# Attention and mixture of experts on one core: issues moved in the prologue and in the blocks, the last sums laid over 128 partitions

## The chip, the cores and the metric

One core of a Trainium2 chip runs the whole program. The time is device microseconds of one execution; the table gives the median of several runs, and the time and span of the one that was profiled.

## The reference

32 sequences of 100 tokens, width 128, attend to a context of 1444 rows each with 16 heads of 8; then each token goes to the best 2 of 8 experts.

```python
x = x + attention(layernorm(x), ctx, ctx, mask, W_q, W_k, W_v, W_o)
#   scores = q k^T / sqrt(8), clipped to +-50; exp; divided by the sum over 1444 keys; times v; W_o
x = x + moe(layernorm(x), gate_w, w1, w2)
#   top 2 of softmax(x gate_w), shares made to sum to 1; each expert: gelu(x w1) w2, 128 -> 512 -> 128
```

All is float32.

## The kernel before

The program is written by hand: each engine has its own instruction stream, and semaphores order them. TensorE (PE), VectorE (DVE), ScalarE (ACT), GpSimd (POOL) and SP, which only issues DMAs, are blocks of one function. ScalarE and GpSimd issue DMAs too, each in the order of its own stream, so an issue stands in front of the arithmetic that follows it there.

**Prologue.** Weights, x and the contexts of elements 0 and 1 are loaded. VectorE takes the moments of x in groups of four elements (`moments_of`), GpSimd turns variances into 1/deviation (`invert_deviations`, L632), VectorE normalizes the first groups (`first_norm`, L1179 to L1184), TensorE turns and projects them to queries (`turn_tokens`, `project_q`) and the first context to keys (`first_key`, L852). Queries and keys are split into a high and a low part, which SP and ScalarE spread over the partitions by DMAs: `q_rep`, then `q_stack` (L531, L542, L1033) and `k_stack` in three thirds (`stack_third`, L504). The two `q_stack` buffers were set to zero by GpSimd at L641. Before its first attention block ScalarE issues the last 16 elements of x (L1044, 800 KB on 100 partitions).

**Blocks.** For each of the 32 elements b, `attend` on TensorE, ScalarE and VectorE walks through 20 chunks of two or three score units: TensorE multiplies `k_stack` with `q_stack` (L816), ScalarE takes the exponential from PSUM (L1058), VectorE clips it (L1214), TensorE weighs the values (L828), some chunks later by `HALF_AT`. Score chunk c+1 waits until the exponential of chunk c-1 is done. Elements 0 and 1 are written out, 2 to 29 are a loop of two elements, 30 and 31 are written out again. Between the chunks lies the preparation of the next element and the end of the one before (`STEPS`, `STEP_AT`): the key projections of the next element at chunks 7, 14 and 14 (L747), values at 12, 17 and 19 (L756), the output projection of the element before at chunk 9, gate and rank at 16 and 19. `project` on VectorE (L1246) adds the attention to x and makes `token`, a tile of 100 x 128; GpSimd normalizes it into `rows` (L688), copies `token` back into `x_all` (L691) and sends `rows` to the experts' table in DRAM (L699).

At the start of block b ScalarE issues the context of element b+2 (`load_blocks`, L979, 720 KB in runs of 128 bytes), into the buffer of which VectorE turned the last third at chunk 11 of the block before. SP does the rest of the transfers of a block in this order (`during`, L551): query stack, four small context tails, filler rows, the three key thirds, spreading of queries two elements on.

**Experts.** Loads of `w1` and `w2`, a table of tiles, then 57 tiles of 128 rows: load, turn, up (L940), gelu (L1088), down (L951), weigh (L1415), indirect store to `expert_outputs` (L725). SP loads eight tiles ahead.

**Last sums.** x plus two expert outputs per token, in eight parts of four elements, with the 100 tokens of an element on 100 partitions. SP issues all 16 loads (L604), then for each part waits for the sums of VectorE and GpSimd (`add_outputs`, L457: three elements on VectorE, one on GpSimd) and stores it (L610).

## Time and profile before

| | us |
|---|---|
| median of 3 runs | 1036.55 (1033.01 to 1038.11) |
| profiled execution | 1029.2 |
| its span | 1027.4 |
| PE busy | 953.8 |
| DVE busy | 808.5 |
| ACT busy | 716.0 |
| POOL busy | 340.0 |

Busy times are of the span. An engine's sequencer (ACTq, SPq) waits and issues, and that isn't counted as busy. PEclk is the granted TensorE clock as a share of full speed. DMA share is the mean busy share of the core's 16 DMA engines. A time in brackets behind a timeline row is the engine's idle time before it, with what ended it.

### The profile page before, as it was taken

The numbers are of one execution on the slowest core, as the hardware profiler recorded it, in microseconds if no ns is written. First come the engines' busy times: TensorE is split into PE (matmuls) and PEld (weight loads), VectorE is DVE, ScalarE is ACT, GpSimd is POOL, SyncE is SP. The second block draws the span as 40 slices with busy tenths as digits, with TensorE's granted clock in tenths as the row PEclk, the third lists the DMA queues.
The fourth block names the chain that finished last, engine by engine and source line by source line (L and its number), as shares of the span: only waits on it lengthen the run. The fifth ranks groups of instructions, "written<-read, shape, count | busy, mean of one in ns | idle before, by whom it ended". The sixth has DMA issues, their size and how long they took to land.

```text
span 1027.4 us, 31365 instructions
## 1 busy us (share of the span) xinstructions
PE 953.8 (93%) x9974; PEld 695.5 (68%) x9975; DVE 808.5 (79%) x2140; ACT 716.0 (70%) x941; POOL 340.0 (33%) x422
## 2 busy tenths in 40 slices
PE   3799999999999999999999999999999996599980
PEld 2566666666666666666666666666666773599980
DVE  5477888888888888888888888888888985444433
ACT  2577878787878787878787878787878774244430
POOL 3182322222222222222222222222222234255554
PEclk9699999999999999999999999999999999699995
DMA  6755666666666666666666666666666663122216
GB/s 182 182 150 173 186 189 188 186 188 189 186 188 186 189 187 189 186 189 188 187 186 189 186 189 186 189 186 187 189 188 186 184 229 86 41 66 67 66 43 191
DMA packets 312438, 172.70 MB, mean 168 GB/s; under 512 B 205274, under 2 KB 260518, under 8 KB 312406
## 3 DMA queue, kind: packets, MB, share of 16 engines
q1 hardware_dynamic: 131898, 142.19, 42.4%
q10 hardware_dynamic: 175612, 23.48, 14.5%
q0 software_dynamic: 4896, 6.63, 2.1%
q8 instruction: 17, 0.28, 0.1%
q14 instruction: 15, 0.12, 0.0%
HBM read 36.83 MB, written 22.08 MB: 57 GB/s over the span
## 4 chain that ended last, share of the span: by engine, by line
PE 88%; DMA 2%; ACT 2%; issue 2%; SPq 2%; DVE 1%; POOL 1%; ACTq 1%; POOLq 0%; DVEq 0%
PE scores L816 32%; PE o_sum L828 28%; PE scratch L747 7%; PE scratch L756 7%; PE scores L940 5%; PE scores L951 5%; ACT probs L1058 2%; SPq L604 1%; DMA q_stack<-q_rep 1%; ACTq L979 1%; PE scratch L794 1%; DMA x_all<-in_x_dram 1%; PE scratch L751 0%; DMA q_and_ctx<-expert_outputs 0%; POOL rows L688 0%
## 5 line engine op out<-in xcount | busy, mean ns | idle before, releaser
L1058 ACT ACTIVATE probs<-scores 128x800 f32<-128x800 f32 (+1 forms) x640 | 603.8, 973 | 152.2 <-PE scores L816 139.8
L816 PE MATMUL scores<-q_stack,k_stack 128*128 128x400 f32 x1536 | 412.9, 385 | 15.2 <-DMA q_stack<-q_rep 9.2
L1214 DVE TENSOR_SCALAR probs<-probs 128x800 f32<-128x800 f32 (+1 forms) x640 | 402.4, 661 | 16.9 <-ACT probs L1058 11.8
L816 PEld LDWEIGHTS scores<-q_stack,k_stack 128*128 128x128 f32 x1536 | 250.8, 190 | 140.8 <-ACT probs L1058 84.1
L828 PE MATMUL o_sum<-probs,v_both 128*17 128x200 f32 x6144 | 304.0, 335 | 0.0
L828 PEld LDWEIGHTS o_sum<-probs,v_both 128*17 128x17 f32 x6144 | 158.4, 97 | 109.3 <-issue 39.9
L699 POOL DMA_INDIRECT expert_rows<-rows,row_atu x64 | 71.9, 1124 | 322.0 <-DVE row_atu L1301 290.2
L756 PE MATMUL scratch<-w_turned,ctxT 128*128 128x128 f32 x768 | 101.0, 275 | 0.0
L756 PEld LDWEIGHTS scratch<-w_turned,ctxT 128*128 128x128 f32 x768 | 99.7, 191 | 0.7 <-issue 0.3
L747 PE MATMUL scratch<-ctxT,w_turned 128*128 128x512 f32 x186 | 85.3, 567 | 0.0
L1154 DVE COPY v_both<-scratch 128x512 f32<-128x512 f32 x93 | 63.7, 685 | 20.4 <-PE scratch L756 20.4
L725 POOL DMA_INDIRECT expert_outputs<-ctx_nat,tile_home x57 | 55.7, 977 | 64.4 <-DVE ctx_nat L1415 61.7
L688 POOL TENSOR_SCALAR rows<-token,moments,rstd 100x128 f32<-100x128 f32 x64 | 70.7, 1107 | 6.9 <-POOL rstd L684 6.9
L682 POOL TENSOR_SCALAR rstd<-moments 100x1 f32<-100x1 f32 x32 | 32.3, 1011 | 114.7 <-DVE moments L1254 114.6
L1018 ACT COPY k_full<-scratch 128x512 f32<-128x512 f32 (+1 forms) x93 | 52.1, 561 | 19.2 <-PE scratch L747 14.3
L1118 DVE TENSOR_TENSOR k_lo<-k_full,k_hi 128x512 fp32r<-128x512 f32 (+1 forms) x93 | 61.5, 662 | 3.2
L940 PE MATMUL scores<-ctxT 128*128 128x128 f32 x456 | 62.2, 281 | 0.0
L951 PE MATMUL scores<-w_sb,k_full 128*128 x456 | 61.6, 279 | 0.0
L1088 ACT ACTIVATE k_full<-scores 128x512 f32<-128x512 f32 x57 | 34.1, 598 | 38.6 <-PE scores L940 38.0
L940 PEld LDWEIGHTS scores<-ctxT 128*128 128x128 f32 x456 | 57.1, 197 | 0.3 <-issue 0.2
L1116 DVE CAST k_hi<-k_full 128x512 fp32r<-128x512 f32 (+1 forms) x93 | 38.0, 409 | 24.3 <-ACT k_full L1018 24.2
L951 PEld LDWEIGHTS scores<-w_sb,k_full 128*128 128x128 f32 x456 | 56.3, 194 | 0.3 <-issue 0.2
(148 smaller groups left out, 665.7 us busy)
## 6 DMA issues: line engine op xcount, KB each, us to landing
k_stack<-k_hi SPq DMA_DIRECT2D x192, 256.0 KB, 3.5
k_stack<-k_lo SPq DMA_DIRECT2D x192, 256.0 KB, 4.8
expert_rows<-fill SPq DMA_DIRECT2D x32, 406.2 KB
q_and_ctx<-in_ctx_dram ACTq DMA_DIRECT2D x15, 720.0 KB
ctx_nat<-in_ctx_dram ACTq DMA_DIRECT2D x15, 720.0 KB
q_rep<-q_parts SPq DMA_DIRECT2D x126, 50.0 KB
q_stack<-q_rep SPq DMA_DIRECT2D x126, 50.0 KB, 2.6
v_both<-expert_rows SPq DMA_DIRECT2D x57, 65.0 KB, 1.8
```

The costliest lines, as they stand in the source:

```text
L688: ins = nc.gpsimd.tensor_scalar(rows[:, k, TOKEN:D], token[:], moments1[:, 0:1], rstd1[:, 1:2], ALU.subtract, ALU.mult)
L699: nc.gpsimd.indirect_dma_start(out=expert_rows[0:E * CAP, :], out_offset=bass.IndirectOffsetOnAxis(ap=row_atu[:, k:k + 1], axis=0), in_=ro ...
L747: return nc.tensor.matmul(into[:, 0:KEYS[k]], w_turned[:, WK, :], ctxT[:, KEY_COLS[k]], start=True, stop=True)
L756: last = nc.tensor.matmul(scratch[:, j * P:(j + 1) * P], ctxT[:, t * P:(t + 1) * P], w_turned[:, WV, :], start=True, stop=True)
L816: last = nc.tensor.matmul(score_banks(c)[:, m, :], k_stack[p][:, g, t * P:(t + 1) * P], q_stack[p][:, :, g, :], start=True, stop=True)
L828: last = nc.tensor.matmul(sums_of(g, s), v_ones[p][:, t, 2 * g + s, :], probs[:, u, s * PQ:(s + 1) * PQ].rearrange("p (h q) -> p h q", h=2 ...
L940: last = nc.tensor.matmul(hidden_in[n % 2][:, c * P:(c + 1) * P], w1_tile[:, n % 2, c * P:(c + 1) * P], tileT[:, n % 2, :], start=True, st ...
L951: last = nc.tensor.matmul(y_in[n % 2], hiddenT[:, n % 2, c, :], w2_sb[:, bass.ds(expert, 1), c, :].rearrange("f o d -> f (o d)"), start=(c ...
L1058: nc.scalar.activation(probs_of(c), score_banks(c), ACT.Exp, scale=SCALE).then_inc(exp_ready, 1)
L1118: nc.vector.tensor_tensor(k_lo[:, cols], k_full[:, k, 0:KEYS[k]], k_hi[:, cols].bitcast(F32), ALU.subtract).then_inc(k_split, 1)
L1154: nc.vector.tensor_copy(v_ones[p][:, k * KC:(k + 1) * KC, :, 0:2 * DH], scratch[:, bank, :].rearrange("p (t n d) -> p t n d", t=KC, n=PAIR ...
L1214: nc.vector.tensor_scalar(chunk, chunk, LOW, HIGH, ALU.max, ALU.min).then_inc(probs_ready, 1)
```

## The change

Five edits:

- GpSimd zeroes `q_stack` before its first `invert_deviations`, no longer behind it.
- TensorE projects the first queries before the first key third; it waits for two thirds of `ctxT`, as the queries go to the bank that the second was in.
- ScalarE issues the last part of x and the context of element 2 in element 0 behind chunk 3's exponential, and every later context, now of element b+3, behind chunk 14's of block b. Its loop is one turn shorter and four blocks are written out at its end. VectorE waits for the context's tail before the last third of its turning, not before the first.
- GpSimd's copy of `token` into `x_all` goes; SP stores each `token` to a DRAM tensor `tokens`, between the first and the second key third, one element later, and the last two behind the loads of `w1` and `w2`. VectorE's `project` waits for that store and for GpSimd's reading.
- The last sums lie on 128 partitions with 25 tokens each, in parts of 8, 8, 6 and 3 tokens, of which GpSimd adds 2, 2, 1 and 0. SP reloads the attention rows in this layout behind the first eight expert tiles.

```diff
-    YCHUNKS = 8
-    YB = B // YCHUNKS
-    YPOOL = YB // 4
+    PER = B * SQ // P
+    PARTS = [8, 8, 6, 3]
+    PART_AT = [sum(PARTS[:c]) for c in range(len(PARTS))]
+    POOL_TOKENS = [2, 2, 1, 0]
...
+    LOAD_AT = 14
+    LATE_X_AT = 3
...
-        x_all = sb("x_all", [SQ, B, D])
+        x_rows = sb("x_rows", [P, B * D])
+        x_all = x_rows[0:SQ, :].rearrange("q (b d) -> q b d", b=B)
+        x1_all = x_rows[:, 0:PER * D].rearrange("p (t d) -> p t d", t=PER)
...
+        def add_outputs(engine, arithmetic, parts, first_added, both_added):
+
+            engine.wait_ge(x1_loaded, 16)
+            for c, part in enumerate(parts):
                 engine.wait_ge(y_loaded[c], 16 * TOP)
...
+            def keep_token(f):
+
+                sp.wait_ge(moments1_ready, f + 1)
+                sp.dma_start(tokens[f * SQ:(f + 1) * SQ, :] if isinstance(f, int) else tokens[bass.ds(f * SQ, SQ), :], token[:]
+                             ).then_inc(token_kept, 16)
+
             def stack_keys(p, b):
 
                 for k in range(KSTEPS):
                     stack_third(p, b, k)
+                    if k == 0 and later(b, 2):
+                        keep_token(b - 2)
...
+            for f in range(B - 2, B):
+                keep_token(f)
             sp.wait_ge(rows_sent, 16 * TOP * B)
...
             for t in range(NB):
                 load_tile(t, t)
+            sp.wait_ge(token_kept, 16 * B)
+            sp.dma_start(x1_all, tokens.rearrange("(p t) d -> p t d", t=PER)).then_inc(x1_loaded, 16)
...
+            for c in range(len(PARTS)):
                 for k in range(TOP):
+                    sp.dma_start(y_all[k][:, PART_AT[c]:PART_AT[c] + PARTS[c], :],
+                                 part_of(outputs[k * B * SQ:(k + 1) * B * SQ, :], c)).then_inc(y_loaded[c], 16)
+            for c in range(len(PARTS)):
                 sp.wait_ge(out_ready, c + 1)
+                if POOL_TOKENS[c]:
+                    sp.wait_ge(out_ready_pool, c + 1)
+                sp.dma_start(part_of(out.rearrange("b q d -> (b q) d"), c),
+                             x1_all[:, PART_AT[c]:PART_AT[c] + PARTS[c], :]).then_inc(out_stored, 16)
...
-            invert_deviations(0)
             for p in range(2):
                 nc.gpsimd.memset(q_stack[p][:].bitcast(F32), 0.0).then_inc(q_stack_cleared, 1)
+            invert_deviations(0)
...
-                nc.gpsimd.tensor_copy(x_all[:, bass.ds(f, 1), :].rearrange("q o d -> q (o d)"), token[:]).then_inc(token_kept, 1)
...
             pe.wait_ge(w_turned_ready, 1)
+            pe.wait_ge(ctxT_ready, 2)
...
-            first_key(0)
             pe.wait_ge(xT_ready, 1)
             project_q(scores[:, 1, :]).then_inc(q_in_psum, 1)
+            first_key(0)
...
-            act.dma_start(x_all[:, X_PARTS[2], :], x[X_PARTS[2]].rearrange("b q d -> q b d")).then_inc(x_loaded[2], 16)
 
             def attend(b, p):
-                if not (isinstance(b, int) and b + 2 >= B):
-                    if later(b, 2):
-                        act.wait_ge(ctxT_ready, turns_before(b) + KSTEPS)
...
-                    load_blocks(b + 2, p)
                 for c in range(CHUNKS):
...
                     nc.scalar.activation(probs_of(c), score_banks(c), ACT.Exp, scale=SCALE).then_inc(exp_ready, 1)
+                    if not later(b) and c == LATE_X_AT:
+                        act.dma_start(x_all[:, X_PARTS[2], :], x[X_PARTS[2]].rearrange("b q d -> q b d")).then_inc(x_loaded[2], 16)
+                        load_blocks(2, 0)
+                    if c == LOAD_AT and not (isinstance(b, int) and b + 3 >= B):
+                        if later(b):
+                            act.wait_ge(ctxT_ready, turns_before(b + 1) + KSTEPS)
+                        else:
+                            act.wait_ge(scratch_filled, scratch_step(0, FIRST_STEPS[0].index(("turn", KSTEPS - 1))) + 1)
+                        load_blocks(b + 3, 1 - p)
...
-            with act.Fori(1, B // 2 - 1) as i:
+            with act.Fori(1, B // 2 - 2) as i:
                 attend(2 * i, 0)
                 attend(2 * i + 1, 1)
+            attend(B - 4, 0)
+            attend(B - 3, 1)
...
                 if later(f):
-                    dve.wait_ge(token_kept, f)
+                    dve.wait_ge(token_kept, 16 * f)
+                    dve.wait_ge(rows_ready, f)
```

## Rows read from the trace of the kernel before

**Rows 1.** Windows: stretch, length, busy us (instructions) by engine, PEclk, DMA share, GB/s.

```profile
20.40:25.00 4.60, 0.08 (x1) 0.00 (x0) 4.22 (x25) 1.07 (x2) 2.81 (x13) 1.00 0.97 257
25.10:42.00 16.90, 10.04 (x42) 7.50 (x46) 7.08 (x25) 7.23 (x9) 2.16 (x3) 0.50 0.83 206
...
108.00:810.00 702.00, 700.11 (x7626) 486.56 (x7626) 625.53 (x1581) 559.04 (x685) 205.66 (x248) 1.00 0.66 188
```

**Rows 2.** Chain of waits, first 58 us: start us, us, what.

```profile
9.42 3.39 DVE probs L1183 x4
...
13.99 1.05 PE scores L747 x2
...
20.98 8.47 DMA q_stack<-q_rep
```

**Rows 3.** Instructions of L1183: count, ns min/median/max, first and last start us.

```profile
L1183 DVE TENSOR_SCALAR w_sb<-x_all,moments,rstd x12: 334/342/377, 23.3 to 28.2; 100x128 f32<-100x128 f32 x12
L1183 DVE TENSOR_SCALAR probs<-x_all,moments,rstd x4: 327/1472/2807, 9.4 to 12.5; 100x128 f32<-100x128 f32 x4
```

**Rows 4.** Timeline, GpSimd: start us, us, engine line op, tiles.

```profile
9.35 2.79 POOL L641 MEMSET q_stack<- 128x1600 f32 x2
```

**Rows 5.** Context issues of ScalarE, L979, columns as in the third group.

```profile
L979 ACTq DMA_DIRECT2D q_and_ctx<-in_ctx_dram x15: 554/554/3553, 21.4 to 761.5; - x15
```

**Rows 6.** DMA issues, KB, median us to landing: 140 to 800, then 19 to 30.

```profile
k_stack<-k_lo SPq DMA_DIRECT2D x154, 256.0 KB, 4.8
...
q_stack<-q_rep SPq DMA_DIRECT2D x104, 50.0 KB, 2.6
...
k_stack<-k_lo SPq DMA_DIRECT2D x5, 256.0 KB, 8.8
```

**Rows 7.** Chain of waits, 744 to 850 us: key projections at chunk 14.

```profile
754.18 1.56 PE scratch L747 x4
...
780.07 1.56 PE scratch L747 x4
...
805.57 1.56 PE scratch L747 x4
...
830.83 1.56 PE scratch L747 x4
```

**Rows 8.** Timeline where blocks begin, with idle before and releaser: ScalarE, weight loads.

```profile
145.81 2.00 ACT L1058 ACTIVATE probs<-scores 128x1200 f32<-128x1200 f32 x2 [0.51 <-issue]
...
147.04 0.48 PEld L816 LDWEIGHTS scores<-q_stack,k_stack 128*128 128x128 f32 x3 [0.52 <-ACT probs L1058]
...
172.57 0.48 PEld L816 LDWEIGHTS scores<-q_stack,k_stack 128*128 128x128 f32 x3 [0.23 <-ACT probs L1058]
```

**Rows 9.** Timeline, ScalarE: chunk 14's exponential of the same block.

```profile
163.39 1.17 ACT L1058 ACTIVATE probs<-scores 128x1200 f32<-128x1200 f32 x1 [0.61 <-PE scores L816]
```

**Rows 10.** Timeline: SP issuing key stacks; weight loads of chunks 5 and 6.

```profile
151.87 0.86 PEld L816 LDWEIGHTS scores<-q_stack,k_stack 128*128 128x128 f32 x5 [0.33 <-issue]
...
162.58 0.72 SPq L509 DMA_DIRECT2D k_stack<-k_lo  x1
...
166.41 0.54 SPq L509 DMA_DIRECT2D k_stack<-k_hi  x1
```

**Rows 11.** Groups of the last sums: count, busy us, mean ns, idle before us.

```profile
L465 DVE TENSOR_TENSOR x_all<-x_all,q_and_ctx 100x384 f32<-100x384 f32 x8 | 5.5, 692 | 0.3
L462 DVE TENSOR_TENSOR x_all<-x_all,probs 100x384 f32<-100x384 f32 x8 | 4.5, 558 | 11.6 <-DMA q_and_ctx<-expert_outputs 11.6
```

**Rows 12.** Windows, columns as in the first group: key stacks, expert weights, last transfers.

```profile
144.00:146.00 2.00, 2.00 (x17) 1.83 (x16) 1.93 (x6) 1.32 (x4) 0.00 (x0) 1.00 1.04 386
...
838.00:840.00 2.00, 2.00 (x18) 2.00 (x17) 1.93 (x7) 1.55 (x3) 0.00 (x0) 1.00 1.01 356
...
1004.00:1010.00 6.00, 0.00 (x0) 0.00 (x0) 2.50 (x4) 0.00 (x0) 2.94 (x4) 0.50 0.71 214
```

**Rows 13.** Timeline, SP: the first load of the last sums.

```profile
1002.24 0.36 SPq L604 DMA_DIRECT2D probs<-expert_outputs  x1
```

More of the change, by code:

```diff
@@ L94, in xattn_moe @@
     NB = 8
-    YCHUNKS = 8
-    YB = B // YCHUNKS
-    YPOOL = YB // 4
+    PER = B * SQ // P
+    PARTS = [8, 8, 6, 3]
+    PART_AT = [sum(PARTS[:c]) for c in range(len(PARTS))]
+    POOL_TOKENS = [2, 2, 1, 0]
     NOWHERE = 1 << 20
     NT = (TOP * B * SQ + E * (P - 1)) // P
+    assert sum(PARTS) == PER and B * SQ == PER * P
     assert (NT - 1) % NB == 0 and CAP % P == 0
@@ L424, in xattn_moe @@
         y_sent = [sem(f"y_sent{n}") for n in range(NB)]
-        y_loaded = [sem(f"y_loaded{n}") for n in range(YCHUNKS)]
+        y_loaded = [sem(f"y_loaded{c}") for c in range(len(PARTS))]
+        x1_loaded = sem("x1_loaded")
         dve_passed = sem("dve_passed")
```

34 lines of the change are left out of this document (13 added, 21 removed).

## The prediction

> **What bounds the kernel now.** I read the table by windows first, then the chain of waits, then the timelines where the chain leaves TensorE. In the windows [rows 1] the long stretch from 108 to 810 us has TensorE busy 700.1 of 702 us, so ScalarE, VectorE, GpSimd and the DMA queues cost there only where they make TensorE wait. The reader should see two ends in which TensorE does nothing: 20.4 to 29.7 us, where it stands almost still and its granted clock falls from 1.00 to 0.50, the lower of its two levels (1.2 of 2.4 GHz), and the stretch after the experts [rows 12], where a DMA share of 0.71 at 214 GB/s is all that goes on. The chain [rows 2] names what fills the first: four VectorE normalizations of 3.39 us, a key projection of 1.05 us ahead of the queries, and 8.47 us for the landing of one 50 KB query-stack transfer. Inside the long stretch the chain comes by the same key projections once per batch element [rows 7], and their distance is the block's length.
>
> I make the sum against the profiled execution, 1029.2 us (span 1027.4 and 1.8 around it). The median shown is 7.35 us above that; I carry the saving over to it as it is.
>
> **Prologue.** The change puts the two memsets of q_stack ahead of the first deviations on GpSimd. They now run from 9.35 to 12.14 us [rows 4], exactly while VectorE normalizes: those four operations take 327 to 2807 ns, the twelve later ones of the same shape 342 ns at the median [rows 3]. In the change GpSimd does the memsets while it would wait for the first x, so four operations cost what later ones cost when they follow each other, 1.15 us or so; 3.39 - 1.15 = 2.2 us off the chain. The swap of query and first key projection on TensorE takes its 1.05 us from before the queries; ScalarE's copies of the second context third and of xT then come last, which eats some 0.4. I count 2.9 us for both. The added wait for ctxT stands where xT's copy, later on the same ScalarE, is waited for anyway: nothing.
>
> The query stack then goes out 2.9 us sooner, and it meets an empty machine: the last 800 KB of x and the context of element 2, which ScalarE issues today just then (the context at 21.4 us [rows 5]), move into the first attention block, behind chunk 3. In the loop the same transfer lands in 2.6 us at the median [rows 6], against 8.47 [rows 2]. Taking 3.0, as 1 MB of key stacks is ahead of it on SP's queue: 5.5 us. Together 8.4 us; first scores near 21.3 instead of 29.7. Key splits on VectorE move by the same 2.9 and end well before that. VectorE's other preparation will end 3 us sooner too, but after the first scores, so the first clips come late; the weighing of values begins only at chunk 5, and that hides it.
>
> In the first block two things are new. The issue of the context behind x took 3.55 us once, against 0.55 in all its other cases [rows 5], because x filled the queue. This now stops ScalarE, and chunk 3's exponential, of two units and so shorter than the 1.17 us of three [rows 9], hides little of it: a loss of 2 to 3.4 us. Against it, TensorE was at the lower clock from 25.1 to 42 us [rows 1] and would be at the higher one if its idle time shrinks from 9.3 to some 3.3 us; half of its 10 us of work there would go, of which I estimate that ScalarE's pace lets 3 be gained. I take these two as cancelling, with -3 to +2 around it. x's last part lands before chunk 8 asks for it.
>
> **Loop.** Each block began with ScalarE issuing a context load. From the chain [rows 7]: a block that contains the start of an even element takes 780.07 - 754.18 = 25.89 us, an odd one 805.57 - 780.07 = 25.50, and element 30, which loads nothing, 830.83 - 805.57 = 25.26. The cause is in the timeline [rows 8]: the exponential of an even element starts after 0.51 us of idle that nothing but issuing explains, and the third score chunk's weight load waits 0.52 us for it; for an odd element it waits 0.23. The rest of the even excess is the branch of the loops, which stays. Without the load I take 0.51 + 0.23 = 0.74 us per pair; the bounds are 0.48 (0.24 twice) and 0.87 (25.89 + 25.50 - 2 x 25.26). Elements 2 to 29 are 14 pairs: 10.4 us, bounds 6.7 and 12.2. Element 1 adds 0.24.
>
> The load isn't gone, it stands behind chunk 14's exponential. That has three score units and takes 1.17 us [rows 9]; the sequencer issues while the engine works, and 0.55 us [rows 5] with the register work around it fit beneath. If that cover were gone, 0.6 us or more would fall in front of two key copies, in a spot where TensorE has six halves of values to weigh. The wait in front of it, for the last context turn, is met when VectorE has done chunk 11. I count nothing.
>
> The attention rows go to DRAM by SP, one 50 KB transfer per element, between the first and second third of key stacking, with a wait for the row's moments. Behind it are queued the other key thirds and all that SP issues later. SP issues the last transfer of the first third at 162.58 and finishes it at 163.30; it then waits until 166.41 for the next split [rows 10]. The moments belong to chunk 9, and chunk 14 starts at 163.39 [rows 9], so they are there; SP loses only an issue like its 0.54 to 0.72 us [rows 10] out of 3.1 that are idle. GpSimd drops its copies of the rows; it waits for routing anyway. VectorE's new waits, for the DMA of the row before and for GpSimd's reading, look back a whole block. Nothing for all of it.
>
> Reloading 1.6 MB into 128 partitions happens on SP behind the first eight expert tiles; at 356 GB/s [rows 12] it takes 4.6 us, and the next tile is wanted only eight tiles later. Nothing.
>
> **Tail.** Loads of the two outputs and the stores are 3 x 3200 x 512 bytes = 4.92 MB. From the first issue at 1002.24 [rows 13] to the end of the span are 25.2 us; at 216 GB/s 22.8 of them are moving, 2.4 are start and landing. Loads over 128 partitions move at 356 GB/s with a share of 1.01, SBUF to SBUF at 386 [rows 12]; a layout of 100 partitions stays at 0.71. At 356 the bytes need 13.8 us. But the adds now may come last: VectorE's two adds over 384 columns take 558 and 692 ns [rows 11]; parts of 768, 768, 640 and 384 columns make 2.5 + 2.5 + 2.1 + 1.25 = 8.3 us. Start and landing 2.4, first part's 1.05 MB 2.9, adds 8.3, last store 0.39 MB 1.1, and 2.4 again: 17.1 us. That saves 8.1. No row shows a large store from 128 partitions: bounded by 216 (saves next to nothing) and 386 (saves 9), I take the loads' rate, its nearest row.
>
> The Trainium skill speaks against small transfers: "DMA: Bandwidth & Descriptors", section Bandwidth, asks for 1 MiB per transfer and gives 341 GB/s at 1 MB; these are 0.2 to 0.5 MB. By it the bytes alone would take at least 14.4 us, as an estimate, 0.6 more. The trace doesn't show such a loss where transfers follow each other: key stacks of 256 KB reach 386 GB/s [rows 12].
>
> **Sum.** 8.4 + 0 + 0.24 + 10.4 + 8.1 = 27.1 us: the profiled execution would take 1002, the median 1009.
>
> **The rivals.** *The first block gives its gain back.* ScalarE stops for the full 3.4 us, and TensorE, idle before the first scores and in that stop, falls to the lower clock and stays there as it did until 42 us [rows 1]. Gain lost 5 us: 1014. For it: the clock fell within the 9.3 us of idling. Against: more than half of these are gone.
>
> *The stall in the loop only moves.* If the issue at chunk 14 makes the key copies late, or VectorE's waits end next, half to all of 10.4 us stays: 1019 with all. For it: ScalarE copies two key thirds right behind. Against: element 30, with all the work of a block and no load, has 25.26.
>
> *The tail keeps its rate.* If HBM or the 512-byte rows rather than the partitions held it at 216 GB/s, nothing comes of the last part: 1017. Against: 0.71 of the engines' time, where others show 1.01.
>
> *Slower: contexts beside key stacks.* The load now runs with the second and third key thirds. The second third is issued from 166.41 to 168.9 and lands 4.8 us later [rows 6]; scores of chunks 5 and 6, which need it, start about 151.87 in the element before [rows 10], so at 177.5 here: 4 us of room. In the prologue, with x and a context beside them, key transfers took 8.8 us [rows 6], just the 4.0 more. Each microsecond over 8.8 costs 28 us; from 9.8 on the kernel is slower than before. At 10.4 it loses 45: 1054. Against: the load already runs beside the first third in the loop, without a wait of TensorE for keys. The Trainium skill, same page, section "Issuing engines are not separate DMA queues", says that both queues interleave on the same engines; by that rule this collision is to be had, the trace agrees in the 8.8, and the loop's room is what speaks against the time.
>
> **How the numbers follow.** Forecast 0.52, first block 0.18, stall moved 0.13, tail rate 0.09, two of these together (1023) 0.03, keys late 0.05; of the last I put 0.02 where it just cancels the gain. The bounds of the terms (first part 5 to 11, loop 6.7 to 12.2, tail 5 to 9.5) give 1004 to 1020 around the median, and a few microseconds of scatter between runs are as large as the ends: 1000 to 1021. Half a per cent, 5 us, is what a measurement of this kernel can tell from no change: faster 0.94, within it 0.03, slower 0.03.
>
> **What would show it.** First scores at 20.5 to 22 us; the four first normalizations near 340 ns; a ScalarE gap behind chunk 3. Block distances of 25.25 (odd) and near 25.4 (even), no weight load that waits for the first exponential. No TensorE wait for key stacks. A tail at 340 GB/s or more, ending 17 us after the first load. It would be wrong if blocks stayed at 25.5 and more, or the tail's share stayed near 0.7.

## The result

The changed kernel takes 1063.0 us (median; 1059.3 to 1067.3), the kernel before 1037.3 us beside it on the same chip: a ratio of 1.025, 95% interval 1.019 to 1.031. It is slower; 1009 was predicted, with 1000 to 1021 as the range. The profiled execution takes 1064.8 us (span 1063.0), against 1029.2 before. Executions of one kernel lie up to 31 us apart (the kernel before took 1029.7 to 1051.6 in all its runs), so medians and ranges are of all of them, ratios and their intervals of those within 1.5% of the kernel's fastest, and the profile of the kernel before is of one of its shortest.

Where the time went, block by block. A block is taken from the first of its 20 exponentials to the first of the next (starts read from the trace; loop is elements 2 to 30):

```
                    first exponential   block 0   block 1   blocks 2-30 (mean)    first load of the tail to the end
before                    31.07 us       32.52     30.21     744.54 (25.67)        25.2
after                     24.43          40.60     29.90     785.84 (27.10)        17.8
difference                -6.6           +8.1      -0.3      +41.3                 -7.4
```

Both ends gave nearly what was expected, 14.0 us together. The loop took three times as much as they gave. Its blocks are not all slower: 13 of 29 last 25.2 to 25.5 us, as forecast, but 11 last 26.6 to 31.3.

The same table of waits as the page of before has, cut to the loop (105 to 850 us), for after; columns are what waited, for what, us in total, times, longest:

```profile
ACT k_full L1041 <- issue: 33.2, 8, 4.7
...
PE scratch L820 <- ACT k_full L1041: 29.8, 9, 4.2
PE scores L838 <- DMA k_stack<-k_lo: 4.1, 4, 1.9
...
PEld scratch L820 <- ACT k_full L1041: 32.8, 9, 4.5
```

None of these rows is in the kernel before, whose matmuls have one row in this stretch, for exponentials:

```profile
PE scores L816 <- ACT probs L1058: 1.7, 8, 0.6
```

In the changed kernel ScalarE is late with its key copies, eight times, and waits for nothing but "issue" (time in which the profile shows nothing that it waits for). The timeline of ScalarE in one such block shows which issue (start, length, what, idle before):

```profile
300.39 1.17 ACT L1074 ACTIVATE probs<-scores 128x1200 f32<-128x1200 f32 x1 [0.60 <-PE scores L838]
300.61 4.76 ACTq L1002 DMA_DIRECT2D q_and_ctx<-in_ctx_dram  x1
305.56 1.00 ACT L1041 COPY k_full<-scratch 128x512 f32<-128x512 f32 x2 [4.00 <-issue]
```

The context issue that the change put behind chunk 14's exponential takes 4.76 us instead of 0.55 [rows 5], and the two key copies stand behind it. Over the whole run, its group of instructions (count, ns min/median/max, first and last start) against [rows 5]:

```profile
L1002 ACTq DMA_DIRECT2D q_and_ctx<-in_ctx_dram x15: 554/574/5506, 28.1 to 791.6; - x15
L1002 ACTq DMA_DIRECT2D ctx_nat<-in_ctx_dram x15: 554/562/7145, 48.8 to 822.4; - x15
```

The windows say what a stop costs beyond itself: TensorE's granted clock is 0.62 on the mean of the 3.6 us behind it, that is, part of them at the lower level (columns as in [rows 1]); over the loop its mean is 0.98 where [rows 1] has 1.00:

```profile
300.50:305.40 4.90, 2.24 (x8) 1.11 (x6) 1.43 (x2) 1.06 (x1) 1.00 (x1) 1.00 0.54 181
305.40:309.00 3.60, 2.81 (x33) 1.52 (x37) 2.76 (x6) 2.95 (x5) 0.00 (x0) 0.62 0.38 79
...
108.00:848.00 740.00, 705.80 (x7590) 489.99 (x7589) 626.16 (x1577) 551.76 (x681) 190.23 (x220) 0.98 0.67 179
```

The two ends. The four first normalizations fell to the cost of later ones (group of instructions, against [rows 3]):

```profile
L1211 DVE TENSOR_SCALAR probs<-x_rows,moments,rstd x4: 343/344/347, 9.1 to 9.8; 100x128 f32<-100x128 f32 x4
```

The chain of waits to the first scores comes, as in the kernel before, by the first key projection, its split on VectorE and its stacking on SP, and only then by the query stack. [rows 2] leaves out these two pieces of the chain before (start, us, what):

```profile
16.31 0.61 DVE k_hi L1162
...
17.74 0.53 SPq L509
```

The chain after:

```profile
12.13 1.63 PE scores L773 x2
13.76 1.72 PE scores L769 x2
15.48 0.02 issue
15.50 0.70 DVE k_hi L1190
...
17.01 0.53 SPq L517
...
20.25 2.56 DMA q_stack<-q_rep
```

Behind these first scores TensorE is at the lower level nearly all the time, as in the kernel before (columns as in [rows 1]):

```profile
23.00:37.00 14.00, 11.16 (x51) 7.93 (x52) 8.92 (x32) 7.75 (x9) 3.42 (x11) 0.51 0.80 236
```

At the end, the window of the last sums' loads, where [rows 12] had a share of 0.71 and 214 GB/s:

```profile
1046.50:1050.00 3.50, 0.00 (x0) 0.00 (x0) 0.00 (x0) 0.00 (x0) 0.00 (x0) 0.50 0.94 351
```

and the first adds, now of up to 768 columns, against [rows 11] (count, ns min/median/max):

```profile
L470 DVE TENSOR_TENSOR x_rows<-x_rows,probs x4: 803/1105/1340, 1050.3 to 1057.6; 128x768 f32<-128x768 f32 x2, 128x640 f32<-128x640 f32 x1, 128x384 f32<-128x384 f32 x1
```

### The profile page after: what moved, and what is told of

It is laid out like the page before. It is cut to its first block, busy times and chain, and to the rows that moved or that the text cites. A ratio compares the mean times of both kernels' runs of the same rounds, so it can differ in the third digit from the quotient of the medians.

```text
span 1063.0 us, 31362 instructions
## 1 busy us (share of the span) xinstructions
PE 967.6 (91%) x9974; PEld 702.4 (66%) x9975; DVE 808.1 (76%) x2132; ACT 711.3 (67%) x941; POOL 316.9 (30%) x380
## 4 chain that ended last, share of the span: by engine, by line
PE 78%; DMA 6%; SPq 5%; ACTq 5%; issue 2%; DVE 2%; ACT 1%; POOL 1%; POOLq 0%; DVEq 0%
PE scores L838 27%; PE o_sum L850 25%; PE scratch L778 7%; PE scores L963 5%; PE scores L974 5%; PE scratch L769 5%; ACTq L1002 5%; SPq L517 3%; DMA q_rep<-q_parts 2%; DMA k_stack<-k_lo 2%; ACT k_full L1041 1%; SPq L547 1%; SPq L494 1%; PE scratch L816 1%; ACT probs L1074 1%
## 5 line engine op out<-in xcount | busy, mean ns | idle before, releaser
L838 PE MATMUL scores<-q_stack,k_stack 128*128 128x400 f32 x1536 | 408.1, 383 | 11.7 <-ACT probs L1074 4.5
L850 PE MATMUL o_sum<-probs,v_both 128*17 128x200 f32 x6144 | 317.1, 345 | 0.0
L850 PEld LDWEIGHTS o_sum<-probs,v_both 128*17 128x17 f32 x6144 | 162.6, 100 | 117.2 <-issue 54.5
L1182 DVE COPY v_both<-scratch 128x512 f32<-128x512 f32 x93 | 63.8, 687 | 22.3 <-PE scratch L778 22.3
L710 POOL TENSOR_SCALAR rows<-token,moments,rstd 100x128 f32<-100x128 f32 x64 | 73.4, 1148 | 6.9 <-POOL rstd L706 6.9
```

Source lines behind the costliest of these rows:

```text
L710: ins = nc.gpsimd.tensor_scalar(rows[:, k, TOKEN:D], token[:], moments1[:, 0:1], rstd1[:, 1:2], ALU.subtract, ALU.mult)
L838: last = nc.tensor.matmul(score_banks(c)[:, m, :], k_stack[p][:, g, t * P:(t + 1) * P], q_stack[p][:, :, g, :], start=True, stop=True)
L850: last = nc.tensor.matmul(sums_of(g, s), v_ones[p][:, t, 2 * g + s, :], probs[:, u, s * PQ:(s + 1) * PQ].rearrange("p (h q) -> p h q", h=2 ...
L1182: nc.vector.tensor_copy(v_ones[p][:, k * KC:(k + 1) * KC, :, 0:2 * DH], scratch[:, bank, :].rearrange("p (t n d) -> p t n d", t=KC, n=PAIR ...
```

## The experiments

First I counted, in the traces' records of single DMA packets, how long a context load of the loop takes from its issue to its last packet, and how many packets of the load before it were still to come when it was issued (a load has 5760 of 128 bytes):

```
                    load, us: median (range)    issue not held: left of the one before   held: left
before              23.7 (23.0 to 24.8)         0                                        never held
after               29.7 (27.8 to 32.0)         0 to 242                                 205 to 812
```

Where an issue was held, 100 to 231 packets of the older load were left when it ended. So ScalarE's queue takes one such load and some 100 to 240 packets more. And the kernel before was closer to the edge than anything in [rows 5] tells: its loads fill 23.7 of the 25.7 us of a block. Theory A: behind chunk 14 a load is issued ahead of the second and third key third, moves at some 6 to 10 KB per us beside them instead of 46, no longer gets through in a block, and the backlog reaches the issue every third block. Rival B: the new token store on SP's queue, which is issued within a microsecond of the context load, holds it.

**Another place: behind chunk 18.**

```diff
-    LOAD_AT = 14
+    LOAD_AT = 18
```

> The changed kernel with the context issue behind chunk 18's exponential instead of chunk 14's; nothing else differs. Theory A (starved load): in the changed kernel a context load, 720 KB in 128-byte runs on ScalarE's queue, is issued ahead of the second and third key thirds and gets little of the DMA engines while these run, so that it needs some 27 us in a block of 25.3; the queue fills over three blocks, and then the issue itself holds ScalarE for 4 to 5 us. Behind chunk 18 most of the two thirds is through, so the load needs some 24 us, fits, and no issue in the loop takes more than 0.7 us: blocks of 25.3 to 25.4, 1008 to 1020 us in all. Theory B (the new token store on SP's queue meets the issue and holds it): the store lies some 3 us ahead of the issue, so the stops go too; no difference is expected between the theories here. If both are wrong and the stop belongs to a place where two loads are on the way at once (context b+3 while b+2 is in use), the stops stay and the time stays near 1060.

Measured: 1032.7 us, ratio 0.991 (0.986 to 0.997). Under both kernels, under the one before by less than a per cent, but not the 1008 to 1020 expected: in the profile (1036.5 us) the loop takes 765.4, 9 blocks last over 26.5, six issues are held. Loads now took 25.4 to 34.4 us, and one is a single piece of the chain that ended last (200 to 262 us; start, us):

```profile
215.31 34.79 DMA ctx_nat<-in_ctx_dram
```

Here VectorE stood in front of its turn until that load had landed. The load was still too slow; only the victim had changed.

**Half of each context.**

```diff
+                rows, width = (slice(0, P // 2), D // 2) if later(b, 5) else (slice(0, P), D)
...
+                              ctx[b, 0:WHOLE * Q, 0:width].rearrange("(i t) (g d) -> g i t d", t=WHOLE, d=Q)
```

> The changed kernel, but from element 5 on only two of the four column groups of a context are loaded (half the descriptors and half the bytes, 64 partitions; the other half stays that of an older element). Place of the issue, token store and all else as in the changed kernel. Theory A (starved load): half the bytes need some 8 us of their own and no more than 10 beside the key thirds, so the queue is empty each time: no issue in the loop over 0.7 us, blocks of 25.3, some 41 us less than the changed kernel, 1015 to 1025. Theory B (token store meets the issue): as many issues as before still meet the token store, stops of 3 to 5 us in about every third block, time near 1060.

Measured: 1018.9 us, ratio 0.984 (0.974 to 0.995); no issue of a half load held, blocks of 25.3 and 25.5. The total is A's. But A's step to it was wrong: half a load took 23.6 to 25.7 us, as long as a whole one in the kernel before, and moved at no more than 27 KB per us where a whole load reaches 54. The load in four transfers, below, explains it.

**The token store later.**

```diff
-                    if k == 0 and later(b, 2):
-                        keep_token(b - 2)
+                if later(b, 2):
+                    keep_token(b - 2)
```

> The changed kernel with the token store of a block moved on SP's queue from behind the first key third to behind the last one, some 6 us after the context issue. Theory A (starved load): the store is 50 KB and does not matter; stops of 4 to 5.5 us in every third block stay, blocks of 27.3 us on average, 1055 to 1070. Theory B (token store meets the issue): the stops go, 1015 to 1025.

Measured: 1063.8 us, ratio 1.028 (1.016 to 1.040), loop 788.5 us, mean block 27.2. The store is not the cause; B falls. The loss took another form, though: in this profile (1067.3 us) only some 10 us of issue time were held, and TensorE waited for keys instead (table of waits, 105 to 850 us):

```profile
PE scores L838 <- DMA k_stack<-k_lo: 27.4, 13, 3.4
PE scratch L820 <- ACT k_full L1041: 6.1, 3, 2.2
```

**Only the move of the loads, in the kernel before.**

```diff
...
-                    load_blocks(b + 2, p)
...
+                    if c == LOAD_AT and not (isinstance(b, int) and b + 3 >= B):
...
+                        load_blocks(b + 3, 1 - p)
```

> The kernel before with one part of the change alone: from element 3 on a context is issued behind chunk 14's exponential of the block three before, instead of at the start of the block two before. Prologue, copies of the attention rows and last sums are the old ones, and there is no token store. Theory A (starved load): the same stops as in the changed kernel's loop, 30 blocks of 27.3 instead of 25.7 on average: 40 to 55 us slower than the kernel before, 1075 to 1095. Theory B (token store): no store, no stops, and the block start is freed of its issue: some 10 us faster, 1025 to 1032.

Measured: 1070.3 us, ratio 1.034 (1.020 to 1.048); loop 788.4 us, 44 more than before. The move of the loads alone brings the loop's loss, without prologue, tokens or tail. It comes in two forms again, late keys and late key copies (profile of 1076.3 us):

```profile
PE scores L817 <- DMA k_stack<-k_lo: 23.9, 12, 3.1
PE scratch L799 <- ACT k_full L1019: 9.3, 5, 3.5
```

**The loads put back, all else as changed.**

```diff
+                if later(b) and not (isinstance(b, int) and b + 2 >= B):
...
+                    load_blocks(b + 2, p)
```

> The changed kernel with its context issues where the kernel before has them: context b+2 at the start of block b, from element 1 on (context 2 stays behind chunk 3 of block 0, with x). What is left of the change is the prologue, the kept tokens and the last sums. Theory A (the load moved into the key stacks is the whole loss): no issue in the loop holds ScalarE, blocks 2 to 30 average 25.7 as in the kernel before, block 0 costs some 1.6 us more than before for its one stop at chunk 3; the prologue gives 6.6 and the tail 7.4 us: about 12 us faster than the kernel before, 1020 to 1028. Rival (the token store or the other additions cost in the loop as well): blocks of 26 or more, 1030 or above.

Measured: 1032.6 us (1023.3 to 1042.8), ratio 0.992 (0.987 to 0.997): faster than before, less than expected. In the profiled execution (1042.7 us) 8 blocks last over 26.5 us; the others last 25.49 and 25.88, within 0.02 of [rows 7]. So the token store, the changed waits and the reload cost an undisturbed block nothing. Whether they make late loads more frequent isn't shown: the profile of the kernel before has no late block. First exponential at 22.16, 8.9 us sooner than before.

**Behind chunk 1 of the next block, then with a later turn.**

```diff
+                    if c == 1 and later(b) and not (isinstance(b, int) and b + 2 >= B):
...
+                        load_blocks(b + 2, p)
```

> The changed kernel with context b+2 issued behind chunk 1's exponential of block b, where an exponential hides the issue and the last key third is through the queue. Theory A: the load starts some 1.5 us later than at the block's start, meets less of the last third, takes 22 to 23 us and lands at 24 to 25 of 25.3 us; no stops, blocks of 25.3 to 25.5, unless VectorE's first turn, which waits for the landing at chunk 0 of the next block, comes late by up to 1 us: 1010 to 1022. Rival (a load needs 24 us wherever it is put): it lands after the next block has begun, VectorE stands in front of its turn in every block and with it the clips, blocks of 25.7 or more, 1020 to 1040.

Measured: 1056.1 us, ratio 1.019 (1.011 to 1.027). The rival's side: loads took 21.6 to 32.4 us, and VectorE stood for them (105 to 850 us):

```profile
DVE ctxT L1171 <- DMA ctx_nat<-in_ctx_dram: 20.8, 6, 5.3
DVE ctxT L1171 <- DMA q_and_ctx<-in_ctx_dram: 16.9, 5, 5.5
```

```diff
-    TURN_AT = [0, 7, 11]
+    TURN_AT = [2, 7, 11]
...
+            sp.dma_start(x_all[:, X_PARTS[2], :], x[X_PARTS[2]].rearrange("b q d -> q b d")).then_inc(x_loaded[2], 16)
```

> As the run before with context b+2 behind chunk 1, and two further moves: VectorE's first turn waits behind chunk 2 instead of chunk 0 (2.5 us more room for the landing), and the late part of x goes on SP's queue behind the key thirds of the prologue, so that context 2 alone is issued behind chunk 3 of block 0. Theory A: no stop in block 0 (32.5 us or less instead of 34.1 with the stop), blocks of 25.3: 1006 to 1016, faster than both kernels. Rival: the turn behind chunk 2 makes the first key copy at chunk 7 late or the last exponentials of the block wait for clips, blocks above 25.6, 1018 or more.

Measured: 1048.2 us, ratio 1.007 (1.003 to 1.012). Block 0 fell to 32.6 as expected; blocks of 29 to 32 us stayed. The packet counts show why a small shift costs so much. In the kernel before, from 251 to 263 us, the load alone moves 46 KB per us; under the first key third it drops to 6 to 15, it has 2 to 3 us of gap for its last 70 KB, and then the two late thirds run by themselves. A load that misses the gap creeps at 6 KB per us under both of them and is 6 to 9 us late. The windows of that block in the kernel before (columns as in [rows 1]; alone, first third, gap, late thirds):

```profile
251.00:263.00 12.00, 12.00 (x152) 7.48 (x143) 10.68 (x23) 8.96 (x11) 3.31 (x5) 1.00 0.48 95
263.00:268.00 5.00, 5.00 (x39) 3.64 (x38) 3.96 (x8) 4.23 (x5) 4.54 (x5) 1.00 0.83 262
268.00:271.00 3.00, 3.00 (x54) 1.93 (x53) 2.90 (x7) 2.46 (x4) 0.00 (x0) 1.00 0.46 142
271.00:276.00 5.00, 5.00 (x36) 4.36 (x34) 4.62 (x18) 4.15 (x6) 0.00 (x0) 1.00 1.03 365
```

**Half of the competing bytes.**

```diff
-                cols = slice(k * KC * P, (k + 1) * KC * P)
+                cols = slice(k * KC * P, (k + 1) * KC * P if not later(b, 4) else k * KC * P + KC * P // 2)
```

> The changed kernel, but from element 4 on every transfer of the key stacks carries only 256 of its columns (half the bytes of the first two thirds, and 256 of 512 in the last one); the rest of a stack stays that of an older element. Context issues stay behind chunk 14. Theory A (key stacks starve the load): with half of the competing bytes the load needs 21 to 23 us instead of 27 in a block of 25.3, the queue is empty at each issue, no stop: 1015 to 1025. Rival (two loads on one queue are too many whatever runs beside): the stops stay, 1055 to 1065.

Measured: 1018.2 us, ratio 0.980 (0.971 to 0.988). Loads of 21.0 to 22.3 us, no issue held behind element 4, no wait for keys over 0.6 us, blocks of 25.31 and 25.48. The key stacks are what the load meets.

**Behind chunk 19; and a wait that keeps late thirds behind the load.**

```diff
-    LOAD_AT = 14
+    LOAD_AT = 19
```

> The changed kernel with context b+3 issued behind chunk 19's exponential, the block's last, instead of chunk 14's. Theory A as it stands after the runs with the issue behind chunks 18 and 1 (a load moves 47 KB per us while no key third runs and some 10 beside one, so that it must be through in the gap of 2 us between the first and the second third; where it misses the gap it lies under both late thirds, lands 6 to 9 us later, and ScalarE or VectorE stands): the issue is 1.6 us earlier than at the start of the next block and hidden by an exponential, most of the last third is through, the gap is met in most blocks: 1010 to 1025, with single blocks of 28 to 32 us where it is missed. Rival (every place but the block's start loses): 1030 to 1060.

Measured: 1034.7 us, ratio 0.997 (0.993 to 1.001), not to be told from the kernel before. Above the range: loads of 23.5 to 32.4 us, five blocks over 26.5.

```diff
+                    if k == 1 and i is not None:
+                        sp.wait_ge(ctx_loaded[1 - p], 16 * (i + 2))
+                        carry_wait(sp, sp_passed)
```

> The changed kernel with the context issues at the start of the block, as in the run with the loads put back, and one wait more: SP issues the second key third of a block only when the context of that block has landed, so a load never lies under the late thirds. Theory A: the thirds wait 1 to 1.5 us at most, TensorE wants the second third 4 us later still, and no load lands after its block: no stop, every block 25.5 or 25.9, all runs within 5 us of each other, 1018 to 1026. Rival (the late blocks come from something else than the missed gap): single blocks of 28 to 32 us stay and runs scatter from 1020 to 1043 as without the wait.

> The two before together: contexts behind chunk 19, the second key third behind the landing of the block's context, and the late part of x on SP's queue behind the prologue's key thirds. Theory A: the load lands 1.5 us sooner than in the run with the wait and the issue at the block's start, the thirds do not wait, the issue is hidden: blocks of 25.25 to 25.4, block 0 at 32.6, 1005 to 1015, faster than both kernels. Rival (the wait of SP only passes the delay on to TensorE): a wait of TensorE for key stacks of a microsecond or more in most blocks, 1025 or more.

Measured: 1078.5 and 1080.6 us, ratios 1.039 (1.035 to 1.044) and 1.041 (1.037 to 1.046). Both rivals' side: holding the thirds back passes the delay to TensorE. In the first one's table of waits (105 to 850 us; the second has 45.7 us over the whole span):

```profile
PE scores L841 <- DMA k_stack<-k_lo: 38.3, 15, 4.0
```

A second third issued 5.4 us later than in the kernel before made TensorE wait 3.7 us in the next block (element 11), one 4.0 us later made it wait 1.0 (element 4): the room is some 2 to 3 us, and loads of 23.0 to 27.9 us hold the thirds back by more.

**Half of each run.**

```diff
+                width = Q // 2 if later(b, 5) else Q
...
-                              ctx[b, 0:WHOLE * Q, :].rearrange("(i t) (g d) -> g i t d", t=WHOLE, d=Q)
+                              ctx[b, 0:WHOLE * Q, :].rearrange("(i t) (g d) -> g i t d", t=WHOLE, d=Q)[:, :, :, 0:width]
```

> The changed kernel, issue behind chunk 14 as there, but from element 5 on only the first 16 of each run of 32 columns are loaded: as many runs, 64 instead of 128 bytes each, on all 128 partitions; the rest of a context stays that of an older element. If a load's time goes by the number of its runs, nothing gets shorter: stops in about every third block, 1050 to 1068. If it goes by bytes, the load needs some 12 to 15 us, no stop, 1015 to 1022. The run in which 64 of 128 partitions were loaded, at half the rate, could not tell the two apart.

Measured: 1033.5 us, ratio 0.997 (0.993 to 1.000), between the two sides. The same 5760 runs with half the bytes took 21.4 to 24.2 us: 7 less than whole ones in this place. No issue was held in the loop, but TensorE still waited 11.7 us for keys. Neither runs nor bytes alone are the price.

**The turn behind chunk 4.**

```diff
-    TURN_AT = [0, 7, 11]
+    TURN_AT = [4, 7, 11]
```

> The changed kernel with the loads put back to the block's start, VectorE's first turn of a context behind chunk 4 instead of chunk 0, and the late part of x on SP's queue behind the prologue's key thirds. If VectorE's stand in front of the turn is what a late load costs, blocks with a late load fall from 28 to 32 us to 26 to 28, and all comes to 1008 to 1020. If the next issue or the key stacks pass it on, single blocks of 28 to 32 us stay: 1020 to 1043, as with the turn behind chunk 0.

> The changed kernel with the issue behind chunk 18, VectorE's first turn behind chunk 4 and the late part of x on SP's queue as in the run beside it. If VectorE's stand is the price, blocks of 25.3 and some of 26 to 28: 1005 to 1018. If ScalarE's held issue is the price (with the turn behind chunk 0 the longest took 7.4, 4.0 and 3.3 us), blocks of 28 to 32 stay behind such issues, 1018 to 1040.

Measured: 1038.4 us (1020.7 to 1046.7), ratio 0.991 (0.983 to 0.999), and 1039.2 us (1021.2 to 1052.2), ratio 0.994 (0.987 to 1.001). Both medians lie above the 1032.9 us of the kernel before beside them, so neither is a gain. VectorE's stand in front of the turn is gone from their tables of waits, the scatter of runs is not. In the profiles (1033.2 and 1021.2 us) blocks of 28.9 and 30.1 stay in the one, none over 27 in the other. The held issue passes a late load on as well: each of those two blocks ends with a context issue that is held (3.6 and 5.2 us), and in the other profile none is held for more than 2.5 us.

**The load in four transfers.** In the half load the rate had gone with the number of column groups. Theory C: a load in one piece uses too few DMA engines. One transfer for each group of 32 partitions leaves bytes, runs and queue as they are; there are four issues instead of one.

```diff
-                act.dma_start(ctx_cols[p][:, 0:WHOLE * Q].rearrange("p (t d) -> p t d", d=Q),
-                              ctx[b, 0:WHOLE * Q, :].rearrange("(i t) (g d) -> g i t d", t=WHOLE, d=Q)
+                act.dma_start(ctx_cols[p][g * Q:(g + 1) * Q, 0:WHOLE * Q].rearrange("p (t d) -> p t d", d=Q),
+                              ctx[b, 0:WHOLE * Q, g * Q:(g + 1) * Q].rearrange("(i t) d -> i t d", t=WHOLE)
...
```

> The changed kernel with each context load cut into four transfers of 180 KB, one for each column group of 32 partitions, issued behind chunks 14, 15, 16 and 17 (one each) instead of all behind chunk 14; bytes, 128-byte runs and queue are the same. Theory C (a load in one piece is spread over no more engines than it has column groups, four, and so moves at 54 KB per us at best; two groups moved at 27): a group of 32 partitions is spread over all 16, moves four times as fast, and the whole load is through in 5 to 10 us; no issue held, no wait for keys or contexts, blocks of 25.3 to 25.5, block 0 some 5 us shorter than in the changed kernel: 1005 to 1018. Theory A as it stood (720 KB in short runs beside 3 MB of key stacks are too much for the queue): nothing gained, blocks of 27, 1050 to 1068. The Trainium skill, page 'DMA: Bandwidth & Descriptors', section 'Why a DMA increments its semaphore by 16 and not by 1', says that the number of engines is the largest up to 16 that divides the slowest dimension of both sides: four for the load in one piece, 16 for a group; theory C agrees with it.

Measured: 1016.2 us (1013.1 to 1018.8), ratio 0.980 (0.972 to 0.987). In the changed kernel's own place the loss is gone: blocks of 25.48 to 25.51, the load through 10 to 15 us after its first issue although it meets the late thirds. The window of the loop, in which the changed kernel's TensorE was busy for 705.80 us at a clock of 0.98:

```profile
108.00:848.00 740.00, 737.63 (x8082) 514.75 (x8081) 662.85 (x1677) 594.01 (x726) 210.91 (x233) 1.00 0.71 192
```

The packet records show theory C's step itself. Each load in one piece leaves 4 packets of 4 bytes on ScalarE's queue, each half load 2, each of the four transfers 16; and in the loop never more than 8, 4 and 30 packets of contexts are on the way at once. That fits four, two and sixteen engines with up to two packets each.

> The changed kernel with the four transfers of context b+2 behind chunks 0 to 3 of block b. Theory C: the load is through by chunk 8, long before the turn of the next block, and meets at most the end of the last key third: blocks of 25.3 to 25.5, 1003 to 1016, and runs that lie within a few microseconds of each other. Theory A: as with the load behind chunk 1 in one piece, 1045 to 1060.

Measured: 1012.4 us (1011.0 to 1014.0), ratio 0.977 (0.969 to 0.984): faster than both kernels, and its runs lie within 3.1 us. Loads take 7.0 us from the first of four issues to the last packet, at 143 KB per us in the median from first to last packet. The window with a load (columns as in [rows 1]):

```profile
270.00:275.00 5.00, 5.00 (x74) 3.23 (x66) 4.78 (x13) 3.93 (x5) 2.08 (x2) 1.00 1.21 216
```

TensorE is busy all of it. ScalarE's timeline there shows the third and fourth issue under exponentials; 0.52 us before chunk 3's exponential, which only issuing explains, stay, and cost TensorE nothing:

```profile
270.37 1.17 ACT L1074 ACTIVATE probs<-scores 128x1200 f32<-128x1200 f32 x1
270.51 0.74 ACTq L1002 DMA_DIRECT2D ctx_nat<-in_ctx_dram  x1
272.06 0.84 ACT L1074 ACTIVATE probs<-scores 128x800 f32<-128x800 f32 x1 [0.52 <-issue]
272.20 0.58 ACTq L1002 DMA_DIRECT2D ctx_nat<-in_ctx_dram  x1
```

> The kernel before with nothing but its context loads cut into four transfers, behind chunks 0 to 3 of the block at whose start they stood (context 2 in the same way in block 0). Theory C: a load of 5 to 10 us can be missed by no gap; the issue in front of the first exponential is gone, 0.74 us a pair: blocks of 25.3 to 25.5 instead of 25.7, 8 to 12 us faster than the kernel before, 1022 to 1029, with less scatter. Theory A: no gain or a loss, 1035 to 1060.

Measured: 1029.5 us, ratio 0.993 (0.989 to 0.996); loop blocks of 25.37 and 25.47. Its loop takes 738.3 us, 6.2 less than in the profile of the kernel before, of the 10.4 that the change was forecast to give; its first exponential comes 2.0 later and its first block takes 5.3 more. The rest of the change is worth the other 17 us.

> As the run with four transfers behind chunks 14 to 17, but behind chunks 16 to 19, where ScalarE has no key copies to make. Theory C: blocks of 25.3, 1003 to 1016, a little under the run beside it if an issue ahead of the key copies costs anything. Theory A: 1030 to 1060.

Measured: 1077.8 us, ratio 1.037 (1.027 to 1.047): both theories missed it. The load is fast here too (11 to 14 us), no key and no context is late; the blocks of the loop last 27 to 30 us. The timeline of ScalarE, behind chunks 17 to 19, beside SP issuing the last key third:

```profile
311.77 0.57 ACTq L1002 DMA_DIRECT2D q_and_ctx<-in_ctx_dram  x1
312.52 0.84 ACT L1074 ACTIVATE probs<-scores 128x800 f32<-128x800 f32 x1
312.67 1.21 ACTq L1002 DMA_DIRECT2D q_and_ctx<-in_ctx_dram  x1
313.92 0.20 ACT L1048 ACTIVATE gate_exp<-gate_diff 100x1 f32<-100x1 f32 x1 [0.56 <-issue]
314.07 0.84 ACT L1074 ACTIVATE probs<-scores 128x800 f32<-128x800 f32 x1
314.22 1.92 ACTq L1002 DMA_DIRECT2D q_and_ctx<-in_ctx_dram  x1
316.67 1.90 ACT L1074 ACTIVATE probs<-scores 128x1200 f32<-128x1200 f32 x2 [1.75 <-PE scores L838]
```

An issue of 0.57 us becomes one of 1.21 and 1.92, no longer fits under a two-unit exponential of 0.84, and the next chunk is late. That SP issues at the same time is not enough to stretch them: with chunks 14 to 17 the issues behind 16 and 17 met one of SP's in all 27 blocks of the loop and took 0.58 and 0.57 us in the median. One such block of that run, ScalarE's issue and SP's beside it:

```profile
316.29 0.57 ACTq L1002 DMA_DIRECT2D ctx_nat<-in_ctx_dram  x1
...
316.56 0.84 SPq L517 DMA_DIRECT2D k_stack<-k_hi  x1
```

The issue behind chunk 19 is held by its own queue, as far as the packets tell: 2840 to 2880 packets of the transfers before it are left when it starts, 1458 (median) when it ends, and behind chunk 17 in the run beside it 1373 were left. Behind chunk 18 1468 are left, about as many as the 1440 behind chunk 16 in the run beside it (0.58 us); why it takes 1.24 us there (medians) stays open.

## Why the prediction was wrong

- **Loop, the step that failed: "That has three score units and takes 1.17 us; the sequencer issues while the engine works, and 0.55 us with the register work around it fit beneath. ... I count nothing."** The 0.55 us was taken as the price of an issue; I never asked how long the load itself runs. It ran 23.7 of 25.7 us, and behind chunk 14, with more of it beside key stacks, 29.7: no longer through in a block, so that every third issue or so was held, for up to 5.5 us. The trace of the kernel before could have told: 720 KB at the 95 GB/s of a stretch without key thirds, of which about half is the load's. A mean DMA share of 0.66 [rows 1] hid it, since it is a mean over engines, and the load uses four of them. Measured +41.3 us against -10.4.
- **The gain in the loop was in the right place and sized too high.** Where the load is cut into four, a pair of blocks takes 25.37 + 25.47 = 50.84 us, against 25.89 + 25.50 = 51.39 [rows 7]: 0.55 per pair, in the bounds 0.48 to 0.87, below the 0.74 taken. The whole loop gained 6.1 us, against 10.4 and a lower bound of 6.7.
- **The slower rival was the right collision at 0.05.** "Contexts beside key stacks" was put down by the room of keys, 4 us, and by the missing waits of TensorE beside the first third. Keys were late in two of the profiles (27.4 and 23.9 us); in the changed kernel's own it was the load that lost, and its queue. The argument "the load already runs beside the first third without a wait" looked at the wrong victim. With keys held back on purpose (38.3 us of waits) the room proved to be some 2 to 3 us, not 4. The Trainium skill's rule cited there, that both queues share the same engines, agrees with the run with half of the key bytes, where a load took 21.3 us instead of 29.7.
- **Prologue: 8.4 forecast, 6.6 measured.** The normalizations came as forecast, and the query stack landed in 2.56 us instead of 8.47, as counted. "Key splits on VectorE move by the same 2.9 and end well before that" failed: in both kernels SP issues the first key third ahead of its part of the query stack, so the key split was on the chain already, and to project the queries first took nothing off it. The stack was issued 0.7 us sooner (20.25 against 20.98 [rows 2]), not 2.9. In the run with the loads put back the same instructions issued it 2.3 us sooner and gave 8.9 us. The difference is in TensorE's two projections, 1.63 and 1.72 us here, 0.91 and 0.87 there, 1.63 and 0.94 behind chunk 18; why they vary between executions stays open.
- **First block: nothing forecast, +8.1 measured.** The stop behind x was right (2.94 us, 2 to 3.4 forecast). Not foreseen was the next issue, of context 3 behind chunk 14: held for 7.14 us, since context 2, kept back by x, was still on the way until 56.8 us. Behind chunk 18 it was not held (0.62 us), and the block took 34.1. The gain set against the stop, TensorE at the higher clock, did not come: the granted clock was 0.51 on the mean from 23 to 37 us.
- **Tail: 8.1 forecast, 7.4 measured.** The loads' rate carried over (351 GB/s), the adds came last, behind the second part's loads, which landed at 1052.78 us, and the end was 17.8 us after the first load, 17.1 forecast. The sum's last store is 3 tokens, 0.20 MB and not 0.39, which makes the forecast 16.5. The Trainium skill's 341 GB/s at 1 MB ("DMA: Bandwidth & Descriptors", section Bandwidth) was exceeded here by transfers of 0.2 to 0.5 MB queued behind each other.
- **What was counted at nothing** (token store, VectorE's waits, reload) cost an undisturbed block nothing: 25.49 and 25.88 with the loads put back.

With the load cut into four, the change takes 1016.2 us in its own place, and 1012.4 with the loads at the block's start, 22 and 26 us under the kernel before beside them. That this comes near the forecast 27 is partly luck: from profile to profile it is 18.2 (1029.2 to 1011.0), with 8.8 from the prologue, 6.1 from the loop, 7.6 from the tail, 3.6 lost in the first block, where three of the four issues behind x still take 3.0 to 4.1 us, and under 1 us elsewhere. The rest of the medians' difference lies in longer executions of the kernel before, of which there is no profile.

## What to carry to other kernels

Before moving a transfer, work out how long it runs and compare that with the period it has, not only what its issue costs; here a load that filled 23.7 of 25.7 us held its issuing engine once more of it ran beside key stacks. A low mean DMA share says nothing of a transfer that runs on a few engines only: look at its own rate, and at the outermost dimension of its pattern (here 54 KB per us at most in one piece, 143 in the median cut into four).

## What the runs showed of the hardware

- The rate of a transfer goes with the outermost dimension of its pattern: 4 groups in one transfer at most 54 KB per us, 2 groups 27, a group of 32 partitions by itself 129 to 164 in most loads, for the same 128-byte runs, with 4, 2 and 16 closing packets of 4 bytes. The Trainium skill gives the number of engines by that dimension ("DMA: Bandwidth & Descriptors", section "Why a DMA increments its semaphore by 16 and not by 1": the largest number up to 16 that divides the slowest dimension of both sides); the runs agree in direction, at 2.4 to 3 times for four times the engines.
- A full queue holds the issue, and the engine's next instructions stand behind it: in the changed kernel's loop issues with 0 to 242 of the 5760 packets of the load before left were not held, issues with 205 to 812 left were, for 0.8 to 5.5 us (7.1 in the first block, with 2950 left).
- Beside key stacks (2 KB packets, 360 to 372 KB per us by themselves) a load of 128-byte packets in one piece drops from 46 to between 6 and 15 KB per us. Where it is caught beneath them, they run at 334 to 344 KB per us and then, near their end, at 88 (changed kernel, 283 to 285 and 286 to 288 us): a quarter of the rate, as if only the load's four engines had some of them left. No run separated that.
- Context issues of 0.57 us took 1.2 to 1.9 us behind chunks 18 and 19, and 0.57 to 0.58 behind chunks 16 and 17, in both places beside issues of SP.
